# One run of 16 head groups instead of two runs of 8, in a two-layer transformer kernel

### Which function is being tuned?

```python
h = _layernorm(x) * (1 + ca) + sa                    # per batch
q = (h @ w_q).reshape(B, S, 8, 4, 128)               # 8 groups of 4 query heads
k = (h @ w_k).reshape(B, S, 8, 128)                  # one key head a group
v = (h @ w_v).reshape(B, S, 8, 128)
scores = einsum('bqhgd,bkhd->bhgqk', q, k) * 128 ** -0.5   # causal mask
probs = softmax(scores)
attn = einsum('bhgqk,bkhd->bqhgd', probs, v).reshape(B, S, 4096)
x = x + ga * (attn @ w_o)                            # w_o: 4096 x 512
```

### What does the change do?

The two runs over groups become one run over 16 groups. In groups 1 to 4 each group also turns one 128-column chunk of both later batches: SyncE loads it, GpSimd normalises it, TensorE turns it into the bank of the key and value projections, ScalarE modulates it twice (full and high part), VectorE takes the low part, and SyncE stores both to DRAM. In group 7 the stored parts of the later batches replace those in `hT`, half at unit 2 and half at unit 6. The attention output of the first pair is gated, stored and cleared in group 8, while that group runs. In every group but the last, the next group's first key projection goes ahead of `outputs` at unit 5. The buffers for the rows of a whole batch go away.

```diff
-                def over_pairs(eng, prologue, body, flush):
-                    for pair in range(NPAIRS):
-                        prologue(pair, NKV * pair)
-                        body(NKV * pair, True, False)
-                        with eng.Fori(NKV * pair + 1, NKV * (pair + 1) - 1) as g:
-                            body(g, False, False)
-                        body(NKV * (pair + 1) - 1, False, True)
-                        flush(pair, NKV * (pair + 1))
+                LAST_0 = NKV - 1
+                assert DC < LAST_0
+                def over_groups(eng, prologue, body, flush):
+                    prologue()
+                    body(0, False)
+                    with eng.Fori(1, 1 + DC) as g:
+                        body(g, True)
+                    with eng.Fori(1 + DC, LAST_0) as g:
+                        body(g, False)
+                    body(LAST_0, False)
+                    body(NKV, False)
+                    with eng.Fori(NKV + 1, NG - 1) as g:
+                        body(g, False)
+                    body(NG - 1, False)
+                    flush(NG)
...
+                        def load_chunk(g, i):
+                            reached(sp, n_turned, turn_job(g, i))
+                            sp.dma_start(xr[:], mid_t[PAIR + i, :, :, bass.ts(g - 1, P)]).then_inc(ld_x[PAIR], 16)
+                        def store_chunk(g, i):
+                            sp.wait_ge(n_lo, turn_job(g, i) + 1)
+                            for k in range(2):
+                                sp.dma_start(later[i, k, bass.ds(g - 1, 1)].rearrange("c p s -> p (c s)"), hp[k][:].bitcast(F32)) \
+                                    .then_inc(later_stored, 16)
+                        def take_later(i):
+                            sp.wait_ge(later_stored, 32 * PAIR * DC)
+                            for k in range(2):
+                                sp.dma_start(hT[k][:, :, i * S:(i + 1) * S].bitcast(F32), later[i, k].rearrange("c p s -> p c s")) \
+                                    .then_inc(later_in, 16)
...
+                                if turns and u in (0, 4):
+                                    load_chunk(g, u // 4)
+                                if turns and u in (3, 7):
+                                    store_chunk(g, u // 4)
+                                if at_group(g, LAST_0) and u == 2:
+                                    sp.wait_ge(q_full, UNITS * g + GQ)
+                                    take_later(0)
+                                if at_group(g, LAST_0) and u == 6:
+                                    sp.wait_ge(q_full, UNITS * (g + 1))
+                                    sp.wait_ge(v_full, PAIR * (g + 1))
+                                    take_later(1)
+                                if at_group(g, NKV):
+                                    for t in ((0, 1), (2,), (3,), (4,), (5,), (6, 7), (), ())[u]:
+                                        store_out(0, t)
...
+                        def gate(pair, t):
+                            pool.wait_ge(acc_done, NP * (NKV * (pair + 1) - 1) + t + 1)
+                            pool.wait_ge(gates_copied, GATES + PAIR * pair + t // TB + 1)
+                            nc.gpsimd.tensor_tensor(acc[:, t, :], acc[:, t, :], gate_r[:, t // TB, :],
+                                                    ALU.mult).then_inc(gated, 1)
+                        def normal_chunk(g, i):
+                            pool.wait_ge(ld_x[PAIR], ROWS + 16 * (turn_job(g, i) + 1))
+                            nc.gpsimd.sem_inc(waits_seen, 1)
+                            for t in range(TB):
+                                n = (PAIR + i) * TB + t
+                                last = nc.gpsimd.tensor_scalar(xr[:, t, :], xr[:, t, :], mv_2[:, n, 0:1], rstd_2[:, n:n + 1],
+                                                               ALU.subtract, ALU.mult)
+                            last.then_inc(n_xh, 1)
...
+                            if at_group(g, 0):
+                                pool.wait_ge(std_late, 2)
+                            if turns:
+                                normal_chunk(g, 0)
+                            if ends:
+                                for t in range(4):
+                                    gate(0, t)
                             if more:
                                 pool.wait_ge(k_full, PAIR * g + 2)
                                 pool.wait_ge(kv_in, 32 * g + 64)
                                 take(wk, wk_in, head(0), wk_split)
                             next_q(0)
+                            if ends:
+                                gate(0, 4)
                             next_q(1)
+                            if ends:
+                                gate(0, 5)
                             if more:
                                 pool.wait_ge(v_full, PAIR * g + 2)
                                 take(wv, wv_in, head(0), wv_split)
+                            if ends:
+                                gate(0, 6)
+                                gate(0, 7)
                             for h in range(GQ):
                                 out_row(h)
+                            if turns:
+                                normal_chunk(g, 1)
+                            if ends:
+                                pool.wait_ge(stored, 16 * NP)
+                                clear(range(NP))
...
+                        def free_bank(g, i):
+                            pe.wait_ge(k_ready, PAIR * g + (i + 2))
+                        def gate_row(pair, i):
+                            free_bank(NKV * (pair + 1) - 1, i)
+                            gate_rows(pe, BANK_K, 1, MOD_GA, PAIR * pair + i).then_inc(gates_ps, 1)
+                        def turn_chunk_of(g, i):
+                            free_bank(g, i)
+                            pe.wait_ge(n_xh, turn_job(g, i) + 1)
+                            for t in range(TB):
+                                last = nc.tensor.transpose(ps[:, BANK_K, t * P:(t + 1) * P], xr[:, t, :], ident[:])
+                            last.then_inc(n_turned, 1)
+                        def prologue():
+                            k_project(0, 0)
+                            q_project(0, 0)
+                            v_project(0, 0)
+                            q_project(0, 1)
+                            pe.wait_ge(mods_done, MODS_LATE)
+                        def body(g, turns):
+                            first, last = at_group(g, 0), at_group(g, NG - 1)
                             for u in range(UNITS):
                                 scores(g, u)
                                 if u < 6:
@@ -1232,52 +1323,46 @@
                                     out_project(g - 1, 7)
                                 if u >= 6:
                                     out_project(g, u - 6)
+                                if u == 5 and not last:
+                                    if at_group(g, LAST_0):
+                                        pe.wait_ge(later_in, 32)
+                                    k_project(g + 1, 0)
                                 if u >= 2 or not first:
                                     outputs(g, u - 2)
                                 if u == 1:
+                                    if at_group(g, NKV):
+                                        pe.wait_ge(later_in, 64)
                                     k_project(g, 1)
+                                if u in (2, 6) and turns:
+                                    turn_chunk_of(g, u // 4)
+                                if u == 2 and ends_pair(g):
+                                    gate_row(g // NKV, 0)
                                 if u == 3:
+                                    if turns:
+                                        pe.wait_ge(n_hf, turn_job(g, 0) + 1)
+                                    if ends_pair(g):
+                                        pe.wait_ge(gates_copied, GATES + PAIR * (g // NKV) + 1)
                                     v_project(g, 1)
-                                if u == 5 and not last:
-                                    k_project(g + 1, 0)
+                                if u == 6 and at_group(g, LAST_0):
+                                    gate_row(0, 1)
                                 if u == 7 and not last:
+                                    if turns:
+                                        pe.wait_ge(n_hf, turn_job(g, 1) + 1)
+                                    if at_group(g, LAST_0):
+                                        pe.wait_ge(gates_copied, GATES + PAIR)
                                     v_project(g + 1, 0)
-                        def flush(pair, g):
-                            def gate_row(i):
-                                if i == 0:
-                                    pe.wait_ge(vt_ready, PAIR * g)
-                                else:
-                                    pe.wait_ge(gates_copied, GATES + PAIR * pair + i)
```

(172 more changed lines are left out.)

99 lines of the change are left out of this document (21 added, 78 removed).

### What did one profiled run look like?

How to read it: one execution, slowest core, us unless ns; L and a number is a source line. 1 busy time by engine, 2 the same in 40 slices (tenths; PEclk the granted TensorE clock), 3 DMA queues, 4 the chain that set the end, 5 groups by cost and what they waited for, 6 DMA issues and landing times. The chain is left out here.

```text
span 2058.0 us, 29860 instructions
## 1 busy us (share of the span) xinstructions
PE 1899.9 (92%) x9271; PEld 1574.5 (77%) x9271; DVE 1257.9 (61%) x2985; ACT 1111.4 (54%) x2574; POOL 457.6 (22%) x434
## 2 busy tenths in 40 slices
PE   7689588999999999997889999999999977999999
PEld 3467277888888888886778888888888855788887
DVE  5853856666666666666566666666666646634444
ACT  3344366566666666663656666666666634623333
POOL 0710741403124031232213131231312111000100
PEclk9679799999999999999999999999999988999999
DMA  9100254554545545454445445355453455311010
GB/s 359 36 1 1 103 148 142 163 154 147 167 130 163 158 140 174 124 170 140 147 136 170 149 147 178 117 166 155 148 175 118 136 169 158 99 57 43 19 61 20
DMA packets 162787, 266.82 MB, mean 130 GB/s; under 512 B 18328, under 2 KB 107416, under 8 KB 162720
## 3 DMA queue, kind: packets, MB, share of 16 engines
q1 hardware_dynamic: 159120, 259.69, 40.7%
q10 hardware_dynamic: 3600, 6.29, 1.0%
HBM read 169.46 MB, written 96.47 MB: 129 GB/s over the span
## 5 line engine op out<-in xcount | busy, mean ns | idle before, releaser
L1442 DVE CUSTOM_DVE_ANT_0 ps<-ps,mask 128x512 f32<-128x512 f32 (+3 forms) x512 | 236.2, 522 | 365.1 <-PE ps L1165 364.8
L1126 PE MATMUL ps<-hA,wq 128*128 128x512 f32 x1536 | 385.9, 400 | 2.7 <-DVE qT L1427 1.5
L1198 PE MATMUL ps<-wo,oT 128*128 128x512 f32 x1536 | 372.2, 393 | 5.5 <-issue 3.3
L1331 ACT ACTIVATE pt<-pd 128x1280 fp32r<-128x1280 f32 x128 | 163.2, 1275 | 364.6 <-PE ps L1180 327.2
L1198 PEld LDWEIGHTS ps<-wo,oT 128*128 128x128 f32 x1536 | 286.8, 189 | 65.0 <-issue 3.6
L1126 PEld LDWEIGHTS ps<-hA,wq 128*128 128x128 f32 x1536 | 279.2, 188 | 59.8 <-issue 1.9
L1180 PE MATMUL ps<-pt,V 128*128 128x512 f32 (+2 forms) x1152 | 259.9, 356 | 62.4 <-DVE pt L1466 62.4
L1312 ACT ACTIVATE probs<-ps,nmax 128x512 f32<-128x512 f32 (+3 forms) x512 | 262.5, 529 | 57.3 <-DVE nmax L1442 57.2
L1180 PEld LDWEIGHTS ps<-pt,V 128*128 128x128 f32 x1152 | 199.5, 194 | 96.3 <-issue 72.3
L1320 ACT ACTIVATE probs<-probs,rinv 128x512 f32<-128x512 f32 (+3 forms) x512 | 246.2, 552 | 31.6 <-DVE rinv L1448 31.6
L1165 PE MATMUL ps<-kT,qT 128*128 128x512 f32 (+2 forms) x1152 | 223.4, 339 | 0.0
(11 more groups left out here) (205 smaller groups left out, 2638.7 us busy)
## 6 DMA issues: line engine op xcount, KB each, us to landing
turned_blocks<-tp SPq DMA_DIRECT2D x128, 640.0 KB, 2.9
pd<-turned_blocks SPq DMA_DIRECT2D x512, 160.0 KB, 3.3
wq_in<-in_L_attn_w_q_dram SPq DMA_DIRECT2D x16, 1024.0 KB, 6.5
wo_in<-in_L_attn_w_o_dram SPq DMA_DIRECT2D x16, 1024.0 KB, 6.8
wm<-in_L_wmod_dram SPq DMA_DIRECT2D x3, 2048.0 KB, 12.8
X<-in_L_attn_x_dram SPq DMA_DIRECT2D x4, 1024.0 KB, 10.7
wm_a<-in_L_wmod_dram SPq DMA_DIRECT2D x2, 2048.0 KB, 22.9
wk_in<-in_L_attn_w_k_dram SPq DMA_DIRECT2D x16, 256.0 KB, 3.8
```

Of the source, the lines that this page charges most:

```text
L1126: last = nc.tensor.matmul(ps[:, bank, :], w[i][:, c, cols], hT[k][:, c, b * S:(b + 1) * S], start=(c == 0 and n == 0), stop=(c == DC - 1 a ...
L1198: last = nc.tensor.matmul(ps[:, bank, :], oT[x_][:, b, h, r * P:(r + 1) * P], wo[y_][:, h, :], start=(h == 0 and n == 0), stop=(h == GQ - ...
L1331: nc.scalar.activation(flat(pt[0][:]), flat(pd[:, u % 2]), ACT.Copy).then_inc(phi_done, 1)
L1442: nc.vector.tensor_tensor_reduce(out=v, in0=v, in1=mask[:, TB * P - KEYS[i]:], scale=-1.0, scalar=3e38, op0=ALU.add, op1=ALU.min, accum_ou ...
```

### How fast was the old version?

| | |
|---|---|
| device time, median of 3 | 2051.99 us (2047.43 to 2055.77) |
| the profiled execution: time, span | 2059.78 us, 2058.0 us |
| TensorE (PE) busy in the span | 1899.9 us, 92% |
| VectorE, ScalarE, GpSimd busy | 1257.9, 1111.4, 457.6 us |
| PE busy in 500 to 600 us, inside the first pair | 98.80 of 100 us, granted clock 1.00 |
| PE busy in 920 to 1060 us, from the last group of the first pair into the second pair | 114.37 of 140 us, granted clock 0.94 |
| PE busy in 1060 to 1160 us, inside the second pair | 98.80 of 100 us, granted clock 1.00 |

### Did it help?

The kernel now needs 2.4% less time.

The kernel after takes 2001.97 us (median of 4, 2000.7 to 2006.15) against 2052.89 us before (median of 4): 50.9 us less. The ratio, taken over the single runs, is 0.9759 with a 95% interval of 0.9733 to 0.9784. The forecast was 2011 us, 1999 to 2028 us.

What follows compares the result with a forecast made beforehand. The prediction took TensorE to bound the attention. Waits and lower clock between the pairs (29 us) plus the moved keys (15 us) minus costs (4 us) made 40 us off: 2011 us, range 1999 to 2028 us.

Steps and rivals of the forecast that it cites:

- TensorE bounds the attention: Inside a pair TensorE is busy 98.80 of every 100 us at the full clock, with one wait per group.
- One pipeline removes the waits between the pairs: Between groups 7 and 8, output projections as filler remove nearly all of 24 + 5 = 29 us.
- The keys ahead of the late product: At unit 5, 2.9 us of key projection hides a 1.2 us wait in 13 groups or so: about 15 us.
- The costs: Group 7's transfers, clearing the first pair's sums in group 8, and extra steps of eight chunks: 4 us allowed for all.
- what was feared: In group 7, 1 MB loads behind the output weights may hold up the next unit's bounce by a few us.
- the wait at unit 5: TensorE's only wait inside a pair, ahead of the product of probabilities and values: about 1.2 us for each group.

### Why was the prediction right, and where it was off?

In what follows a group is one key head with its four query heads, worked off in 8 units (head and batch), and the late product is the product of probabilities and values at unit 5, ahead of which TensorE waits in every group of the kernel before.

The main cause of the 50.9 us is idle time of TensorE that found matmuls to fill it. It came from two independent parts: one pipeline over all groups, and the next keys ahead of a late product. Each was measured alone. With the one pipeline but the keys in their old place the kernel gained 29.4 us; the kernel before with nothing but the keys moved gained 23.5 us; together they gained 50.9 us. The forecast total was 40 us off the kernel before; two terms missed in the same direction, the keys too small and the costs too large, and the measured time came 3 us inside the lower end of the range.

- **TensorE bounds the attention, so that only its waits and its clock can give time back.** Right. Its busy time fell by 6 us only, while the span fell by 57 us, and inside the attention it went from 98.8% to 100% busy.
- **One pipeline removes the waits between the pairs: 24 us idle and 5 us of lower clock.** Right. Over groups 7 and 8, the turn between the pairs, 25.6 us of idle time went, all there was, and about 7 us of slow matmuls. Most of it is the one pipeline's: with it and the keys in their old place the stretch fell from 206.84 to 172.74 us, 3.8 us of which are transposes that moved to other groups; the keys alone gave 4.1 us there. That it was the overlap, and not the early turning of the rows, was shown by draining group 7 before group 8 while all else stayed: that kernel gained 24.8 us, about what the moved keys give alone (23.5 us). Emptying and filling the softmax chain cost 26.2 us there, 17.5 us of waits and 8.7 us of lower clock for the same matmuls.
- **The keys ahead of the late product give 15 us: 1.2 us in 13 groups.** The mechanism was right, the size was not: this is the mis-sized term of the sum. It measured 23.5 us alone and 21.5 us on top of the merged pipeline. The 12 plain groups (neither the first nor the last of a pair) got shorter by 1.45 us each and not by 1.2 us, 17.5 us in all. (A plain group takes 86.05 us and not some 83 us, which hardly matters here.) The profile's wait is counted from the modelled end of the last matmul, but matmuls overlap. Before, the product starts 4.23 us after the query projection (wq) ahead of it:

```profile
659.09 3.02 PE L1126 MATMUL ps<-hA,wq 128*128 128x512 f32 x12
663.32 1.47 PE L1180 MATMUL ps<-pt,V 128*128 128x512 f32 x6 [1.21 <-DVE pt L1466]
```

  After, the next work is the key projection (wk), which follows without a wait; it starts 2.86 us after the same query projection:

```profile
652.85 3.02 PE L1211 MATMUL ps<-hA,wq 128*128 128x512 f32 x12
655.71 2.88 PE L1211 MATMUL ps<-hA,wk 128*128 128x512 f32 x12
```

  That is 1.37 us, and the first products behind a wait take 0.08 us longer. The other 5.7 us of the 23.5 us came from group 0 (1.6 us) and the turn between the pairs (4.1 us). The first group had a wait of 6.12 us at the same place, which the forecast had not counted. With one pipeline the moved keys shorten that group by 5.6 us (88.14 to 82.50 us), in the kernel before by 1.6 us only; why they differ was not traced.
- **The costs take 4 us back.** Too much: this term came to about nothing, though what was feared did happen. The one pipeline with all its costs, and the keys in their old place, gained 29.4 us, where the forecast had 29 - 4 us, so the costs cannot be told from nothing. The swap of 2 MB behind the output weights in group 7 held up the next unit's bounce. The queue of DMAs (SPq) in the kernel after, the store of the bounce (L1050) and its four loads (L1057), which wait for its landing:

```profile
879.37 0.34 SPq L1050 DMA_DIRECT2D turned_blocks<-tp  x1
882.34 1.74 SPq L1057 DMA_DIRECT2D pd<-turned_blocks  x4
884.12 0.43 SPq L1023 DMA_DIRECT2D wo_in<-in_L_attn_w_o_dram  x1
884.66 0.99 SPq L1039 DMA_DIRECT2D hA<-later_turned  x2
889.01 0.34 SPq L1050 DMA_DIRECT2D turned_blocks<-tp  x1
898.65 1.75 SPq L1057 DMA_DIRECT2D pd<-turned_blocks  x4
```

  The store landed after 9.6 us in place of 3.0 us, yet TensorE was idle for 0.0 us there: the high part of those probabilities is not made until 905.99 us, when a product of TensorE (L1265) frees its buffer:

```profile
905.99 1.28 ACT L1416 ACTIVATE pt<-pd 128x1280 fp32r<-128x1280 f32 x1 [5.33 <-PE ps L1265]
```

  A landing delay of 6.7 us fitted into slack. Likewise VectorE waited 2.6 us in group 8 for the sums to be cleared, and TensorE did not. The transposes of the chunks take 3.4 us, now in groups 1 to 4; before they took 3.8 us between the pairs, so they cost nothing more.
- **What the wait at unit 5 was.** The prediction took it from the row ("DVE pt") without saying what held VectorE. The product needs a low part of the probabilities, which VectorE makes by a subtraction. It was not the bounce through DRAM that held this: ScalarE had read the landed data 2.6 us earlier. Nor was it VectorE's order alone, in which the subtraction stands behind reciprocals that wait for exponentials: with the one pipeline, the keys in their old place and the subtraction moved ahead of the reciprocals, nothing was gained (26.3 us off the kernel before against 29.4 us, a group at 86.05 us), for the subtraction then took 2.40 us beside GpSimd's. Only when GpSimd held back its last two rows of the output weights as well did it take 1.48 us, the wait fall from 1.2 to 0.30 us, a group take 85.14 us and the gain reach 42.1 us. So order and GpSimd held it one behind the other, and 2.7 us of key projection ahead of the product (655.71 to 658.42 us, its start and that of the product) covers both. What GpSimd's waiting is worth without VectorE's new order was not run. By the Trainium skill, page "SBUF — State Buffer", section "SBUF: two separate sides", a VectorE instruction with two SBUF inputs and a GpSimd instruction that reads SBUF exclude each other for a whole instruction; these times agree with it.

### What carries over to other kernels?

Where the engine that sets the time is 99% busy, look at the one wait that it has in each round and put ready work ahead of it; moving one block of 12 matmuls to another place gave nearly half of this change (23.5 of 50.9 us), with nothing else touched. Count such a wait by the distance between starts with and without it, not by the idle figure, and look for it in the first round of a pipeline too, where it was 6.12 us here against 1.2 us. A drain in the middle costs its waits and then the clock behind them, so merging two runs of a pipeline can pay where only moving the work between them out of the way does not: that alone gave 1.3 us here.

### What did the runs show of the hardware?

- VectorE's subtraction of two SBUF tiles (128 x 1280) took 1.48 us alone and 2.40 us when it began 0.25 us into GpSimd's 1.30 us subtraction; GpSimd's cast took 0.62 us alone and 1.88 us beside VectorE's. To take a wait off VectorE's path was worth nothing until GpSimd was kept away.
- Waits of 17.5 us brought 8.7 us of lower clock with them in the drained kernel. The length of a single wait does not settle whether the lower clock follows: six matmuls took 2.58 us behind waits of 2.83 and 3.57 us, but 1.47 us behind one of 3.12 us in group 0 of the kernel before (1.46 to 1.47 us is their time at the full clock behind a wait):

```profile
284.78 1.47 PE L1180 MATMUL ps<-pt,V 128*128 128x512 f32 x6 [3.12 <-DVE pt L1466]
```

- A 640 KB store landed in 9.6 us behind three loads of 1 MB, against 3.0 us, and TensorE was idle for 0.0 us there.
